# Products of field rows formed from a PSUM copy of the plain rows, in a three-layer feature-interaction kernel

## The chip, the cores and the metric

One NeuronCore of a Trainium2 chip runs the whole program. The metric is the device time of one execution in microseconds (us), taken from the first to the last instruction with what lies around them. Engines are named as in the profile: PE is TensorE, whose weight loads (PEld) are shown apart from its matmuls, DVE is VectorE, ACT is ScalarE, POOL is GpSimd, SP is SyncE, which here only issues transfers. SBUF is the working memory, PSUM the memory of eight banks (512 fp32 values in each of 128 partitions) that matmuls write.

## The reference

A batch of 1024 examples has 39 fields (rows) of 16 numbers. Three layers follow each other. Each forms all products of an original field row with a row of the layer before, and takes 128 weighted sums of them; the output of a layer is the sum over the 16 numbers.

```python
def _cin_layer(X0, Xi, W, b):
    Wr = W.reshape(H, F0_, Fi)
    return jnp.einsum('hjk,bjd,bkd->bhd', Wr, X0, Xi) + b[None, :, None]
X0 = embedded_features            # (1024, 39, 16)
Xi = X0
for W, b in Ws:                   # three layers, 128 outputs each
    Xi = _cin_layer(X0, Xi, W, b)
    res.append(Xi.sum(axis=2))
return jnp.concatenate(res, axis=1)
```

## The kernel before, in words

The 1024 x 16 columns are worked through in 32 **steps** of 512 columns. A step has four **tiles** of 128 columns (8 examples), and 16 tiles, so four steps, are a **group**. Three pieces of work run at once in a step g.

**First layer of step g+1.** `form_z` (L420, on DVE) multiplies the plain field rows, slot 0 of the input buffer `xa`, by shifted copies of them, slots 1 to 6, and writes 128 x 512 products to the PSUM bank `z`. There are six such products and a seventh, smaller one (L425) of two slots of its own. ACT rounds `z` to `z_h` (`round_z`, L341), DVE takes the rest `z_l = z - z_h` (`low_z`, L436), and PE multiplies both parts with the parts of the weights into the bank `x1_ps` (`sum_products`, three matmuls, one for the seventh product). There is one `z` bank, so each `form_z` waits for the `low_z` ahead of it. At the end of the step `x1_ps` is rounded to `x1_h` (ACT, L345) and `x1_l` (DVE, L442), and DVE sums it for the output (L447).

**Second layer of step g.** For each tile PE makes ten **chunks** of up to four fields (`layer1`, three matmuls of 512 columns, L253 to L255), each in one of four PSUM banks `y`. A chunk is then weighed by the examples' own field values: even chunks by ACT (four ACTIVATEs to `acc_a` or `prod`), odd ones by DVE (four operations onto `acc_d`). PE starts the chunk four places on when the bank is free. POOL adds what ACT left (four additions of 128 x 512, then three smaller ones) and so makes `x2`. Chunks are counted through a step, 0 to 39, and the engines' programs are written against this count: `FORM_AT` = 0, 4, ... 24 are the places of `form_z`, `ROUND_AT` and `LOW_AT` lie one and two behind, `SUM_AT` six behind, `X1_AT` is 32, `OUT0_AT` is 39. Each engine takes such a piece of work ahead of its own first chunk at or past that place.

**Third layer.** Two tiles behind, PE makes 320 columns of pair sums (`pair_sums`, L290, bank `pair_ps`), which ACT copies to `pair` (`save_pair`, L370). Once a group, in chunks 18 to 23 of its first step, PE makes 78 matmuls more of the group before (`layer2`, L301, bank `r_ps`), and DVE saves these (`save_out2`, L479), ahead of its chunk 23.

Each engine runs its own list in order and waits on counting semaphores. SP loads `xa` of step g+2 (L203) when the first layer's sums of step g are done, at the start of step g.

Of the kernel before, what the change touches and what calls it, by code (L numbers as in the profile page):

```python
# [65 lines left out]
SUM_AT = [r + 6 for r in FORM_AT]  # L66
X1_AT = SUM_AT[-1] + 2
OUT0_AT = X1_AT + 7


PAIR_AT, SAVE_AT = 4, 6
# [25 lines left out]
def cin_kernel(nc, x_all, x_row, w0a, w0b, w1, w2, b0, b1, b2, out):  # L97
    with ExitStack() as ctx:
# [6 lines left out]
        def sem(name):  # L105
            return ctx.enter_context(nc.semaphore(name))
# [1 line left out]
        y = [psum(f"y{b}", [P, CJ, HID]) for b in range(BANKS)]  # L108
        z = psum("z", [P, STEP])
        x1_ps = psum("x1_ps", [P, STEP])  # L110
        pair_ps = psum("pair_ps", [P, TILE_B, JX])
        r_ps = psum("r_ps", [P, GROUP_B])

        w0_a = sb("w0_a", [P, ZT, HID])
        w0_b = sb("w0_b", [P, ZT, HID])
# [45 lines left out]
        s_w1l = sem("s_w1l")  # L161
        s_b = sem("s_b")

        s_z = sem("s_z")
        s_zh = sem("s_zh")
        s_zl = sem("s_zl")
# [83 lines left out]
        @block.tensor  # L250
        def _(pe):
            def split_matmul(out_, w_h, w_l, m_h, m_l, start, stop):
                pe.matmul(out_, w_h, m_h, start=start, stop=False)  # L253
                pe.matmul(out_, w_h, m_l, start=False, stop=False)  # L254
                return pe.matmul(out_, w_l, m_h, start=False, stop=stop)  # L255

            def sum_products(g, t):
                par = (g + t) % 2
                pe.wait_ge(s_zl, ZT * g + t + 1)
                if t == 0 and g > 0:  # L260
                    pe.wait_ge(s_out0, g)
                if t < FULL:
                    split_matmul(x1_ps[:, :], w0_h[:, t, :], w0_l[:, t, :], z_h[par][:, :], z_l[par][:, :],
                                 t == 0, False).then_inc(s_sum0, 1)
                else:
                    pe.matmul(x1_ps[:, :], w0_l[0:LAST_ROWS, t, :], z_h[par][0:LAST_ROWS, :],  # L266
                              start=False, stop=True).then_inc(s_sum0, 1)

            def layer1(tile, c):
                q = tile * CHUNKS + c  # L270
                if q >= BANKS:
                    before, chunk = (q - BANKS) // CHUNKS, (q - BANKS) % CHUNKS
                    if chunk in ACT_CHUNKS:
                        pe.wait_ge(s_act, act_through(before, chunk))
                    else:
                        pe.wait_ge(s_dve, dve_through(before, chunk))
                par, t = tile // TILES % 2, tile % TILES
                js, cols = fields_of(c), slice(t * P, t * P + P)
                bank = bank_of(tile, c)
                split_matmul(y[bank][:, 0:js.stop - js.start, :], x1_h[par][:, cols], x1_l[par][:, cols],  # L280
                             w1_h[:, js, :], w1_l[:, js, :], True, True).then_inc(s_y[bank], 1)

            def pair_sums(tile):
                par, t = tile // TILES % 2, tile % TILES
                if t == 0:
                    pe.wait_ge(s_diag[par], DIAG_LOADS * (tile // TILES // 2 + 1))
                pe.wait_ge(s_x2, tile + 1)
                if tile > 0:
                    pe.wait_ge(s_pair_sb, tile)
                pe.matmul(pair_ps[:, :, :], x2[tile % 2][:, :], diag[par][:, t, :, :],  # L290
                          start=True, stop=True).then_inc(s_pair, 1)

            def layer2(i, js):
                if js.start == 0:
                    pe.wait_ge(s_pair_sb, GROUP_TILES * (i + 1))
                    if i > 0:
                        pe.wait_ge(s_out2, i)
                    else:
                        pe.wait_ge(s_w2, 16)
                for j in range(js.start, js.stop):  # L300
                    last = pe.matmul(r_ps[:, :], w2_s[:, j, :], pair[:, j, :],  # L301
                                     start=(j == 0), stop=(j == FIELDS - 1))
                if js.stop == FIELDS:
                    last.then_inc(s_r, 1)

            pe.wait_ge(s_w0h, 1)
            pe.wait_ge(s_w0l, 1)
            for t in range(ZT):
                if t == FULL:
                    pe.wait_ge(s_w0h, 3)  # L310
                sum_products(0, t)
            for tile in range(NTILES):
                g, t = tile // TILES, tile % TILES
                if t == 0:
                    pe.wait_ge(s_x1l, g + 1)
                for c in range(CHUNKS):
                    r = t * CHUNKS + c
                    if r in SUM_AT and g + 1 < NSTEPS:
                        sum_products(g + 1, SUM_AT.index(r))
                    if c == PAIR_AT and tile >= 2:  # L320
                        pair_sums(tile - 2)
                    n = tile % GROUP_TILES * CHUNKS + c - R_FROM
                    if tile >= GROUP_TILES and 0 <= n < R_CHUNKS:
                        layer2(tile // GROUP_TILES - 1,
                               slice(n * FIELDS // R_CHUNKS, (n + 1) * FIELDS // R_CHUNKS))
                    if tile == 0:
                        pe.wait_ge(s_w1l, c + 1)
                    layer1(tile, c)
            pair_sums(NTILES - 2)
            pair_sums(NTILES - 1)  # L330
            layer2(NGROUPS - 1, slice(0, FIELDS))

        @block.scalar
        def _(act):
            def round_z(g, t, z=z[:, :]):
                par = (g + t) % 2
                act.wait_ge(s_z, ZT * g + t + 1)
                if g > 0 or t > 1:
                    act.wait_ge(s_sum0, ZT * g + t - 1)
                rows = slice(0, P if t < FULL else LAST_ROWS)  # L340
                act.activation(z_h[par][rows, :], z[rows, :], ACT.Copy).then_inc(s_zh, 1)  # L341

            def round_x1(g):
                act.wait_ge(s_sum0, ZT * g + ZT)
# [52 lines left out]
            for tile in range(NTILES):  # L397
                g, t = tile // TILES, tile % TILES
                if t == 0:
                    act.wait_ge(s_xn[g % 2], 16 * (g // 2 + 1))  # L400
                for c in ACT_CHUNKS:
                    r = t * CHUNKS + c
                    if g + 1 < NSTEPS:
                        for k in range(ZT):
                            if r == own_chunk(ACT_CHUNKS, ROUND_AT[k]):
                                round_z(g + 1, k)
                        if r == own_chunk(ACT_CHUNKS, X1_AT):
                            round_x1(g + 1)
                    if c == SAVE_AT and tile >= 2:
                        if tile == 2:  # L410

                            act.wait_ge(s_w1l, CHUNKS)
                        save_pair(tile - 2)
                    weigh(tile, c)
# [4 lines left out]
        def _(dve):  # L419
            def form_z(g, t, z=z[:, :]):  # L420
                x = xa[g % 2]
                if t < FULL:
                    step = dve.tensor_tensor(z, x[:, 1 + t, :], x[:, 0, :], ALU.mult)  # L423
                else:
                    step = dve.tensor_tensor(z[0:LAST_ROWS, :], x[0:LAST_ROWS, 1 + FULL, :],  # L425
                                             x[0:LAST_ROWS, 2 + FULL, :], ALU.mult)
                step.then_inc(s_z, 1)
# [75 lines left out]
            for tile in range(NTILES):  # L503
# [4 lines left out]
                for c in DVE_CHUNKS:  # L508
                    r = t * CHUNKS + c
                    if g + 1 < NSTEPS:  # L510
                        for k in range(ZT):
                            if r == own_chunk(DVE_CHUNKS, LOW_AT[k]):
                                low_z(g + 1, k)
                        for k in range(ZT):
                            if r == own_chunk(DVE_CHUNKS, FORM_AT[k]):
                                if k == 0:
                                    dve.wait_ge(s_x[(g + 1) % 2], 16 * ((g + 1) // 2 + (g + 1) % 2))
                                dve.wait_ge(s_zl, ZT * (g + 1) + k)
                                form_z(g + 1, k)
                        if r == own_chunk(DVE_CHUNKS, X1_AT + 1):  # L520
                            low_x1(g + 1)
                        if r == own_chunk(DVE_CHUNKS, OUT0_AT):
                            sum_out0(g + 1)
                    if i >= 0 and (u, c) == (1, 7):
                        save_out1(i)
                    if i >= 0 and (u, c) == (2, 3):
                        if i == 0:
                            dve.wait_ge(s_b, 2)
                        save_out2(i)
                    weigh(tile, c)  # L530
# [81 lines left out]
```

## Time and profile before

| | |
|---|---|
| time, median of 3 runs | 1195.35 us (1194.69 to 1196.35) |
| the profiled execution's own time | 1196.66 us |
| its span, first to last instruction | 1194.9 us |
| busy: PE / DVE / POOL / ACT | 98% / 86% / 82% / 76% |
| weight loads on PE | 80% |
| mean granted clock of TensorE | 0.993 of full |

The profile is of one execution. The time of that execution is 1.8 us more than its span. The ends of matmuls are modelled and neighbours overlap in the list, so PE's busy share alone doesn't tell whether it is late: the distance from the start of one matmul to the start of the next does. In names the profile leaves buffer numbers out, so `x1_ps` reads as x_ps, `x1_h` as x_h, `w1_h` as w_h. An operation's row shows start, duration, engine, line and what is written and read.

### The profile page before, as it was taken

The page shows a single profiled execution, that of the slowest core. Times are in us where ns is not written, and L with a number is a line of the kernel's source. Part 1 is how long each engine was busy: PE and PEld are TensorE (multiplying, and loading weights), DVE is VectorE, ACT ScalarE, POOL GpSimd, SP SyncE. Part 2 cuts the span into 40 slices and gives each one's busy share as a digit, 9 for nine tenths or more (in the row PEclk, how much of TensorE's full clock was granted, in tenths as well). Part 3 has the DMA queues.
Part 4 walks back from the last instruction along what each step waited for, and adds up shares of the span by engine and source line. Part 5 has one row for each costly group of instructions (what it writes and reads, how often), then busy time and mean ns, then how long its engine had stood idle before and what let it go on. Part 6 is the DMA issues. An engine that isn't in the chain of part 4 may idle for free.

```text
span 1194.9 us, 20407 instructions
## 1 busy us (share of the span) xinstructions
PE 1165.6 (98%) x5328; PEld 952.2 (80%) x5328; DVE 1029.4 (86%) x2965; ACT 905.6 (76%) x2958; POOL 983.3 (82%) x912
## 2 busy tenths in 40 slices
PE   4999999999999999999999999999999999999996
PEld 2888888788887888788887888888888788887885
DVE  5999996999879998899979999799996999969972
ACT  4888885788768886788857888588885788857882
POOL 4989996899868997789978899689896899968983
PEclk9999999999999999999999999999999999999998
DMA  8322221122221122221122221122220222202001
GB/s 299 154 86 86 86 84 38 51 86 85 86 83 27 63 86 85 83 85 33 57 86 84 84 85 44 46 85 85 84 85 3 86 86 86 84 12 76 7 1 53
DMA packets 32837, 89.73 MB, mean 75 GB/s; under 512 B 22096, under 2 KB 26448, under 8 KB 28496
## 3 DMA queue, kind: packets, MB, share of 16 engines
q1 hardware_dynamic: 32000, 87.45, 20.3%
q10 hardware_dynamic: 720, 0.98, 0.3%
q8 instruction: 42, 0.69, 0.2%
q14 instruction: 75, 0.61, 0.2%
HBM read 86.84 MB, written 1.57 MB: 74 GB/s over the span
## 4 chain that ended last, share of the span: by engine, by line
PE 93%; DVE 4%; issue 1%; DMA 1%; POOL 1%; ACT 0%; POOLq 0%; ACTq 0%; DVEq 0%
PE y L253 23%; PE y L255 23%; PE y L254 23%; PE r_ps L301 6%; PE pair_ps L290 6%; PE x_ps L253 4%; PE x_ps L255 4%; PE x_ps L254 4%; DVE acc_d L467 2%; DVE z L423 1%; PE x_ps L266 1%; DMA w_b<-w0b 1%; POOL acc_a L541 1%; DVE z_l L436 1%; DVE out L447 0%
## 5 line engine op out<-in xcount | busy, mean ns | idle before, releaser
L541 POOL TENSOR_TENSOR acc_a<-acc_a,prod 128x512 f32<-128x512 f32 x512 | 694.7, 1357 | 131.1 <-ACT prod L361 82.6
L361 ACT ACTIVATE prod<-y,xn 128x128 f32<-128x128 f32 x2048 | 584.7, 374 | 171.8 <-PE y L255 142.7
L467 DVE SCALAR_TENSOR_TENSOR acc_d<-y,xn,acc_d 128x128 f32<-128x128 f32 x2176 | 616.4, 341 | 69.9 <-PE y L255 66.5
L253 PE MATMUL y<-w_h,x_h 128*128 128x512 f32 (+1 forms) x1280 | 534.3, 417 | 2.7 <-DVE x_l L442 1.7
L255 PE MATMUL y<-w_h,x_l 128*128 128x512 f32 (+1 forms) x1280 | 498.2, 389 | 0.0
L254 PE MATMUL y<-w_l,x_h 128*128 128x512 f32 (+1 forms) x1280 | 497.5, 389 | 0.0
L253 PEld LDWEIGHTS y<-w_h,x_h 128*128 128x128 f32 x1280 | 241.3, 189 | 67.7 <-DVE acc_d L467 11.2
L254 PEld LDWEIGHTS y<-w_l,x_h 128*128 128x128 f32 x1280 | 241.9, 189 | 54.8
L255 PEld LDWEIGHTS y<-w_h,x_l 128*128 128x128 f32 x1280 | 240.9, 188 | 50.5
L361 ACT ACTIVATE acc_a<-y,xn 128x128 f32<-128x128 f32 x512 | 146.6, 370 | 34.3 <-PE y L255 28.9
L423 DVE TENSOR_TENSOR z<-xa 128x512 f32<-128x512 f32 x189 | 171.2, 906 | 0.2
L341 ACT ACTIVATE z_h<-z 128x512 fp32r<-128x512 f32 (+1 forms) x221 | 133.6, 604 | 49.1 <-DVE z L423 39.5
L436 DVE TENSOR_TENSOR z_l<-z,z_h 128x512 fp32r<-128x512 f32 x189 | 127.7, 676 | 0.4 <-ACT z_h L341 0.4
L541 POOL TENSOR_TENSOR acc_a<-acc_a 128x256 f32<-128x256 f32 x128 | 106.3, 830 | 10.0
L541 POOL TENSOR_TENSOR acc_a<-acc_a,acc_d 128x256 f32<-128x256 f32 x128 | 96.1, 751 | 18.7 <-DVE acc_d L467 0.5
L290 PE MATMUL pair_ps<-diag,x 128*128 128x320 f32 x256 | 90.4, 435 | 6.6 <-POOL x L541 6.6
L253 PE MATMUL x_ps<-z_h,w_h 128*128 128x512 f32 x192 | 78.0, 406 | 16.0 <-DVE z_l L436 16.0
L541 POOL TENSOR_TENSOR x<-acc_a 128x128 f32<-128x128 f32 x128 | 75.1, 587 | 18.5 <-POOL acc_a L541 0.4
L301 PEld LDWEIGHTS r_ps<-pair,w_s 128*128 128x128 f32 x624 | 78.3, 196 | 4.5 <-ACT pair L370 1.5
L467 DVE SCALAR_TENSOR_TENSOR acc_d<-y,xn,b_row 128x128 f32<-128x128 f32 x128 | 44.3, 346 | 43.2 <-PE y L255 43.1
L301 PE MATMUL r_ps<-pair,w_s 128*128 128x128 f32 x624 | 78.8, 280 | 0.5 <-ACT pair L370 0.5
L255 PE MATMUL x_ps<-z_h,w_l 128*128 128x512 f32 x192 | 76.5, 398 | 0.0
(34 smaller groups left out, 518.8 us busy)
## 6 DMA issues: line engine op xcount, KB each, us to landing
xa<-x_all SPq DMA_DIRECT2D x31, 2304.0 KB, 8.6
diag<-x_row SPq DMA_DIRECT2D x256, 10.0 KB, 2.0
xn<-x_row SPq DMA_DIRECT2D x32, 80.0 KB, 8.0
w_s<-w SPq DMA_DIRECT2D x1, 2496.0 KB, 14.4
pair<-w SPq DMA_DIRECT2D x9, 256.0 KB, 15.4
out<-out SPq DMA_DIRECT2D x3, 512.0 KB, 2.6
xa<-x_all SPq DMA_DIRECT2D x1, 1024.0 KB, 10.5
xa<-x_all SPq DMA_DIRECT2D x1, 768.0 KB, 7.7
```

Of the source, the lines that this page charges most:

```text
L253: pe.matmul(out_, w_h, m_h, start=start, stop=False)
L254: pe.matmul(out_, w_h, m_l, start=False, stop=False)
L255: return pe.matmul(out_, w_l, m_h, start=False, stop=stop)
L266: pe.matmul(x1_ps[:, :], w0_l[0:LAST_ROWS, t, :], z_h[par][0:LAST_ROWS, :], start=False, stop=True).then_inc(s_sum0, 1)
L290: pe.matmul(pair_ps[:, :, :], x2[tile % 2][:, :], diag[par][:, t, :, :], start=True, stop=True).then_inc(s_pair, 1)
L301: last = pe.matmul(r_ps[:, :], w2_s[:, j, :], pair[:, j, :], start=(j == 0), stop=(j == FIELDS - 1))
L341: act.activation(z_h[par][rows, :], z[rows, :], ACT.Copy).then_inc(s_zh, 1)
L361: last = act.activation(dst[:, s, :], y[bank][:, s, :], ACT.Copy, scale=xn[g % 2][:, t, CJ * c + s:CJ * c + s + 1])
L423: step = dve.tensor_tensor(z, x[:, 1 + t, :], x[:, 0, :], ALU.mult)
L436: dve.tensor_tensor(low[rows, :], z[rows, :], z_h[par][rows, :].bitcast(F32), ALU.subtract).then_inc(s_zl, 1)
L467: step = dve.scalar_tensor_tensor(out=acc, in0=y[bank][:, s, :], scalar=x, in1=acc if f else b1_row[:, :], op0=ALU.mult, op1=ALU.add)
L541: return pool.tensor_tensor(out_, in0, in1, ALU.add)
```

## The change

A new PSUM bank, `x_ps`, holds the plain field rows of a step. ACT copies slot 0 of `xa` there once a step (`plain_x`): for step g+2 ahead of chunk 30 of step g, and for step 1 ahead of its very first chunk. The six full `form_z` of every step but the first then read `x_ps` and one slot of `xa` instead of two slots of `xa`; the seventh is as it was. To free a bank, the pair sums and the third layer's sums share one bank, `third` (320 and 128 of its 512 columns). PE therefore waits, once a group, for DVE's `save_out2` before it writes the next pair sums.

```diff
+PLAIN_AT = FORM_AT[-1] + 6
...
-        pair_ps = psum("pair_ps", [P, TILE_B, JX])
-        r_ps = psum("r_ps", [P, GROUP_B])
+        third = psum("third", [P, STEP])
+        pair_ps = third[:, 0:TILE_B * JX].rearrange("k (b j) -> k b j", j=JX)
+        r_ps = third[:, TILE_B * JX:TILE_B * JX + GROUP_B]
+        x_ps = psum("x_ps", [P, STEP])
...
                 if tile > 0:
                     pe.wait_ge(s_pair_sb, tile)
+                if tile > 0 and tile % GROUP_TILES == 0:
+                    pe.wait_ge(s_out2, tile // GROUP_TILES)
...
+            def plain_x(g):
+                act.wait_ge(s_x[g % 2], 16 * (g // 2 + g % 2))
+                act.wait_ge(s_z, ZT * g)
+                act.activation(x_ps[:, :], xa[g % 2][:, 0, :], ACT.Copy).then_inc(s_xp, 1)
...
+                    if g == 0 and r == 0:
+                        plain_x(1)
+                    if g + 2 < NSTEPS and r == PLAIN_AT:
+                        plain_x(g + 2)
...
-                    step = dve.tensor_tensor(z, x[:, 1 + t, :], x[:, 0, :], ALU.mult)
+                    step = dve.tensor_tensor(z, x_ps[:, :] if g else x[:, 0, :], x[:, 1 + t, :], ALU.mult)
...
                                 if k == 0:
                                     dve.wait_ge(s_x[(g + 1) % 2], 16 * ((g + 1) // 2 + (g + 1) % 2))
+                                    dve.wait_ge(s_xp, g + 1)
```

ACT, around chunk 30 of a step. Before, after two chunks weighed into `prod2` and `prod3`, chunk 30 (`acc_a1`) and the rounding of `x1_ps` follow:

```order
L361 ACTIVATE prod3<-y0,xn0 128x128 [waits s_y0,s_chain]
L361 ACTIVATE prod3<-y0,xn0 128x128 x3
L361 ACTIVATE acc_a1<-y2,xn0 128x128 [waits s_y2,s_x2]
L361 ACTIVATE acc_a1<-y2,xn0 128x128 x3
L345 ACTIVATE x1_h1<-x1_ps,b0_s 128x512 [waits s_sum0]
```

The changed kernel, at the same place:

```order
L376 ACTIVATE prod3<-y0,xn0 128x128 [waits s_y0,s_chain]
L376 ACTIVATE prod3<-y0,xn0 128x128 x3
L356 ACTIVATE x_ps<-xa0 128x512 [waits s_z,s_x0]
L376 ACTIVATE acc_a1<-y2,xn0 128x128 [waits s_y2,s_x2]
L376 ACTIVATE acc_a1<-y2,xn0 128x128 x3
L360 ACTIVATE x1_h1<-x1_ps,b0_s 128x512 [waits s_sum0]
```

The copy is one instruction more in ACT's list, between chunk 28 and chunk 30; nothing else has moved there.

DVE, at the start of a step. Before, the step's first product stands between the end of the last chunk of the old step (`acc_d1`) and the first of the new (`acc_d0`):

```order
L447 TENSOR_REDUCE out0<-x1_ps 128x32
L467 SCALAR_TENSOR_TENSOR acc_d1<-y3,xn1,acc_d1 128x128 [waits s_dve,s_y3]
L467 SCALAR_TENSOR_TENSOR acc_d1<-y3,xn1,acc_d1 128x128 [waits s_dve] x2
L423 TENSOR_TENSOR z<-xa1 128x512 [waits s_zl,s_x1,s_xn0]
L467 SCALAR_TENSOR_TENSOR acc_d0<-y1,xn0,b1_row 128x128 [waits s_y1,s_x2]
```

The changed kernel, at the same place:

```order
L466 TENSOR_REDUCE out0<-x1_ps 128x32
L486 SCALAR_TENSOR_TENSOR acc_d1<-y3,xn1,acc_d1 128x128 [waits s_dve,s_y3]
L486 SCALAR_TENSOR_TENSOR acc_d1<-y3,xn1,acc_d1 128x128 [waits s_dve] x2
L442 TENSOR_TENSOR z<-x_ps,xa1 128x512 [waits s_xp,s_zl,s_x1,s_xn0]
L486 SCALAR_TENSOR_TENSOR acc_d0<-y1,xn0,b1_row 128x128 [waits s_y1,s_x2]
```

The order is the same; the product reads another bank and has one wait more, on the copy.

PE, at chunk 23 of a group's first step, where the third layer's matmuls end. Before, chunk 23 (`y3`) and the next pair sums follow:

```order
L301 MATMUL r_ps<-pair,w2_s 128x128 x7
L253 MATMUL y3<-w1_h,x1_h0 128x512 [waits s_dve]
L254 MATMUL y3<-w1_l,x1_h0 128x512
L255 MATMUL y3<-w1_h,x1_l0 128x512
L290 MATMUL pair_ps<-diag0,x2_0 128x320 [waits s_pair_sb,s_x2,s_diag0]
```

The changed kernel, at the same place:

```order
L310 MATMUL third<-pair,w2_s 128x128 x7
L259 MATMUL y3<-w1_h,x1_h0 128x512 [waits s_dve]
L260 MATMUL y3<-w1_l,x1_h0 128x512
L261 MATMUL y3<-w1_h,x1_l0 128x512
L299 MATMUL third<-diag0,x2_0 128x320 [waits s_pair_sb,s_out2,s_x2,s_diag0]
```

No matmul has moved; the pair sums have gained the wait on `s_out2`.

## Rows read from the trace of the kernel before

**Rows 1.** The profile's page: span, and busy time of PE.

```profile
span 1194.9 us, 20407 instructions
PE 1165.6 (98%) x5328; PEld 952.2 (80%) x5328; DVE 1029.4 (86%) x2965; ACT 905.6 (76%) x2958; POOL 983.3 (82%) x912
```

**Rows 2.** Timeline of PE's matmuls, a stretch of step 13: start, duration, engine, line.

```profile
505.45 0.40 PE L254 MATMUL y<-w_l,x_h 128*128 128x512 f32 x1
505.68 0.40 PE L255 MATMUL y<-w_h,x_l 128*128 128x512 f32 x1
506.09 0.50 PE L253 MATMUL y<-w_h,x_h 128*128 128x512 f32 x1
506.43 0.39 PE L254 MATMUL y<-w_l,x_h 128*128 128x512 f32 x1
```

**Rows 3.** Timeline of SP's queue: loads of xa, one at each step's start.

```profile
495.06 0.33 SPq L203 DMA_DIRECT2D xa<-x_all  x1
...
530.17 0.33 SPq L203 DMA_DIRECT2D xa<-x_all  x1
```

**Rows 4.** Windows of steps 13, 14: length, busy PE, PEld, DVE, ACT, POOL; PEclk, DMA.

```profile
494.34:529.45 35.11, 34.96 (x149) 27.06 (x148) 33.99 (x93) 27.36 (x93) 30.00 (x28) 1.00 0.21 73
529.45:563.15 33.70, 33.70 (x149) 27.52 (x149) 30.86 (x93) 28.18 (x94) 30.50 (x29) 1.00 0.21 76
```

**Rows 5.** Waits within step 13: engine, for whom; us in total, times, longest.

```profile
PEld y L253 <- DVE acc_d L467: 1.9, 4, 0.6
```

**Rows 6.** Waits from 45 to 1165 us, the same columns.

```profile
PEld y L253 <- DVE acc_d L467: 11.2, 24, 0.6
```

**Rows 7.** Timeline of DVE and POOL at the start of step 13.

```profile
495.62 1.29 POOL L541 TENSOR_TENSOR acc_a<-acc_a,prod 128x512 f32<-128x512 f32 x1
495.72 1.75 DVE L423 TENSOR_TENSOR z<-xa 128x512 f32<-128x512 f32 x1
...
496.99 1.06 POOL L541 TENSOR_TENSOR acc_a<-acc_a 128x256 f32<-128x256 f32 x1
```

**Rows 8.** Timeline of DVE at the start of step 14.

```profile
530.84 0.69 DVE L423 TENSOR_TENSOR z<-xa 128x512 f32<-128x512 f32 x1
```

**Rows 9.** Groups by line and form: count, then busy us, mean ns, idle before.

```profile
L423 DVE TENSOR_TENSOR z<-xa 128x512 f32<-128x512 f32 x189 | 171.2, 906 | 0.2
L436 DVE TENSOR_TENSOR z_l<-z,z_h 128x512 fp32r<-128x512 f32 x189 | 127.7, 676 | 0.4 <-ACT z_h L341 0.4
L425 DVE TENSOR_TENSOR z<-xa 102x512 f32<-102x512 f32 x32 | 26.2, 820 | 0.1
L375 ACT ACTIVATE w_h<-pair 128x512 fp32r<-128x512 f32 x9 | 5.3, 623 | 0.3 <-DMA pair<-w 0.3
L487 DVE TENSOR_TENSOR w_l<-w_a,w_h 128x896 fp32r<-128x896 f32 x1 | 1.1, 1093 | 0.4 <-ACT w_h L383 0.4
```

**Rows 10.** Timeline of ACT and PE, chunks 30 to 34 of step 14.

```profile
556.76 1.15 ACT L361 ACTIVATE acc_a<-y,xn 128x128 f32<-128x128 f32 x4 [0.32 <-PE y L255]
...
560.08 1.14 ACT L361 ACTIVATE prod<-y,xn 128x128 f32<-128x128 f32 x4 [0.56 <-PE y L255]
...
558.89 0.64 PE L253 MATMUL y<-w_h,x_h 128*128 128x512 f32 x1
```

**Rows 11.** Timeline of DVE at chunk 3 of step 0, idle before in brackets.

```profile
31.04 1.13 DVE L467 SCALAR_TENSOR_TENSOR acc_d<-y,xn,acc_d 128x128 f32<-128x128 f32 x4 [0.68 <-PE y L255]
```

**Rows 12.** Timeline of PE and DVE where the third layer's sums are saved.

```profile
481.03 0.35 DVE L479 TENSOR_SCALAR out<-r_ps,b 128x128 f32<-128x128 f32 x1 [2.50 <-PE r_ps L301]
...
481.52 0.70 PE L290 MATMUL pair_ps<-diag,x 128*128 128x320 f32 x2
```

**Rows 13.** Timeline of DVE from chunk 25, PE at chunk 31, step 14.

```profile
552.46 1.13 DVE L467 SCALAR_TENSOR_TENSOR acc_d<-y,xn,acc_d 128x128 f32<-128x128 f32 x4 [0.19 <-PE y L255]
...
554.54 2.10 DVE L467 SCALAR_TENSOR_TENSOR acc_d<-y,xn,acc_d 128x128 f32<-128x128 f32 x7 [0.22 <-PE y L255]
...
556.50 0.40 PE L253 MATMUL y<-w_h,x_h 128*128 128x512 f32 x1
```

More of the change, by code:

```diff
@@ L162, in cin_kernel @@
         s_b = sem("s_b")
+        s_xp = sem("s_xp")
         s_z = sem("s_z")
```

## The prediction, before the run

> **What bounds the kernel now.** I read four views, from coarse to fine: the page, the timeline of PE, the windows of single steps, and the chain of waits inside one step.
>
> The page says that PE is busy for 1165.6 of 1194.9 us [rows 1]. Since matmuls overlap in that list, I looked at the distance from start to start. Undisturbed, 512 columns take 0.23 us (505.45 to 505.68). One such distance in [rows 2] is longer: the next matmul starts at 506.09, 0.41 later, and the one behind it another 0.34 later. So this one stall costs 0.18 + 0.11 = 0.29 us. Everything that is not such a stall is PE's own work, which the change leaves as it is: the same matmuls in the same order. The whole question is how many stalls there are, and who causes them.
>
> The loads of `xa` mark the steps. Step 13 lasts 530.17 - 495.06 = 35.11 us [rows 3], and step 14 33.70 us with the same work [rows 4]. The windows show the difference: in step 13 DVE is busy for 33.99 of 35.11 us, in step 14 for 30.86 of 33.70, while POOL and ACT do no more work in one than in the other. In step 13, 4 weight loads of PE wait for DVE's weighing of a chunk, that is for a `y` bank to come free [rows 5]. Over the whole stretch behind the start there are 24 of these waits [rows 6]; at 4 a step that is 6 steps. Step 13 follows a step with the third layer's matmuls (12), and so, I take it, do the others. PE loses 35.11 - 33.70 = 1.41 us in each, **6 x 1.41 = 8.5 us in all**, and almost nothing elsewhere.
>
> Why is DVE late in them? In the timeline the first product of step 13 takes 1.75 us, that of step 14 0.69 [rows 7, 8]. POOL began an addition at 495.62 that lasts 1.29, to 496.91. The product begins at 495.72 and ends at 497.47, about 0.56 behind POOL's end; POOL's next addition begins at 496.99 and takes 1.06. So the two hardly overlap: a product of two SBUF operands waits until POOL's running addition is through, and then POOL waits for it. The mean of the 189 full products is 906 ns [rows 9]; against 0.69 that is 189 x 0.216 = 41 us of DVE's time.
>
> The Trainium skill has the rule behind it (GPSIMD Engine Reference, section Specifications): GpSimd shares its SBUF interfaces with VectorE, with contention where a VectorE instruction has two SBUF inputs. The trace agrees, 1.75 us against 0.69.
>
> **The change, part by part.**
>
> *Products from PSUM.* Six of seven products a step read one SBUF operand. No row shows a DVE product that both reads and writes PSUM. The nearest is `low_z`: same size, one operand from PSUM, one from SBUF, output to SBUF, 676 ns in the mean of 189 [rows 9], though POOL is as busy beside it. The lower bound is this 0.68 us. The upper bound is that reading and writing PSUM don't go side by side, and the 512 elements are paid once more: an element costs (1093 - 690) / (896 - 512) = 1.05 ns (L487 in [rows 9], against 0.69 in [rows 8]), so 0.68 + 0.54 = 1.22 us. I take 0.69, because the product that writes PSUM from two SBUF operands costs no more than `low_z`, which writes SBUF. In a step like 13 the first product alone then gives back 1.75 - 0.69 = 1.06 us. DVE's time in such a step falls to that of step 14 or less, 30.9 us in 33.7, and nothing holds PE. **Term: -8.5 us.**
>
> A rule of the Trainium skill speaks against it (VectorE: DVE Perf Modes, section on the TRN2 errata): an instruction from PSUM has a fixed part of 120 cycles, from SBUF 58, so 62 more, an estimated 0.065 us at 0.96 GHz. By it a product would take an estimated 0.755 us and DVE would gain some 0.4 us less over six products, which the 2.8 us that it has free would take up. The row of `low_z` (676 ns, from PSUM) shows none of it.
>
> *The copy on ACT.* 31 ACTIVATEs of 128 x 512 from SBUF to PSUM. No row has this direction. Nearest is SBUF to SBUF, 623 ns [rows 9]; a cheaper one would change nothing, as it is hidden; the upper bound is POOL's 1.29 for the same size [rows 7], the dearest of any engine. I take 0.62, the same engine's. It stands ahead of chunk 30. ACT was idle there for 0.32 us, and again for 0.56 us two chunks on [rows 10], so chunk 30 is late by about 0.3 and the delay is gone before 560.08. Queued behind the copy are chunk 30 and the rounding of `x1_ps`. PE wants the bank of chunk 30 at 558.89, while ACT has been done with it since 556.76 + 1.15 = 557.91: 0.98 us of cover. Cost nothing. At 1.29 us chunk 30 would be late by 0.97, past the 0.98 less some 0.15 that the weight load wants ahead: 0.14 us in each of 31 steps, 4.3 us, and each 0.1 us beyond costs 3.1 more. Its own waits (the load of two steps on, issued at 530.17 [rows 3], 26 us before; the seventh product, which ACT has rounded by then) are over when it gets there. The next reader is DVE, ten chunks later.
>
> *The first copy* stands ahead of ACT's chunk 0, where the weights have just been rounded. It delays the first product and DVE's chunk 1 by less than 1 us. DVE is idle for 0.68 us ahead of chunk 3 [rows 11]. Cost nothing, at most the 0.3 us that such a delay may exceed it by.
>
> *The shared bank.* Seven times PE's pair sums wait for DVE's save of the third layer's sums. The save runs from 481.03 to 481.38, and the pair sums start at 481.52 [rows 12], but their weights would like to load some 0.2 us before. DVE has been waiting 2.50 us for these sums, so it isn't late. Cost 0 to 0.1 us each, up to 0.7; I take 0.1 in all.
>
> **Sum.** The profiled execution took 1196.66 us, 1.76 more than its span of 1194.9. 1196.66 - 8.5 + 0.1 = 1188.3. It lies 1.31 above the median of the runs, 1195.35; by the same difference the median becomes **1186.9 us** (0.7% less).
>
> **Rivals.**
>
> *Partly given back at the seventh product.* L425 still multiplies two SBUF operands. It now takes 0.82 us in the mean [rows 9], so seldom waits. With POOL slowed less, POOL's additions shift, and this product may meet one in every step. The most seen is 1.06 us of waiting. DVE has 0.19 us idle ahead of chunk 25 and 0.22 ahead of chunk 27, whose last of four operations ends near 555.7, while PE takes that bank at 556.50 [rows 13]: 0.8, less some 0.15 for the weight load. That is 0.19 + 0.22 + 0.65 = 1.06 of cover, just enough. If 0.15 us a step gets through in 25 steps, 3.8 us are given back: 1190.7.
>
> *No relief.* A product with one SBUF operand might wait for POOL as well. Then everything stays: 1195.4. Against it, `low_z` has 676 ns in the mean with POOL busy for 82% of the span.
>
> *Slower: the PSUM-to-PSUM product is dear.* At 1.22 us each, six products take 6 x 0.53 = 3.2 us more than at 0.69, and 33.99 - 30.86 = 3.1 us is what DVE has more to do in step 13 than in step 14 [rows 4]. So all steps become like step 13: 25 more at +1.41 us give +35 on 1195.4, or 1231. It decides from about 1.0 us a product; below that, six times 0.3 us more stay within DVE's free 2.8 us a step.
>
> **How the numbers follow.** Forecast 0.77 (own range 1185.3 to 1188.6), partly given back 0.09, no relief 0.08, slower 0.06. The range reaches from 1185.3 (the runs of before spread by 1.66 us, so as much below) to 1190.7, the second case; the copy's upper bound, 1191.2, lies just outside and is the least likely of the costs. What a measurement of this kernel can tell from no change is 0.2%, 2.4 us. Faster 0.86, the same 0.08, slower 0.06.
>
> **What would show it.** In the profile of the changed kernel: the product from `x_ps` at 0.68 to 0.70 us in the mean, its longest near its shortest; no waits of PE's weight loads for DVE's weighing; steps of 33.7 us, but for those with the third layer's matmuls, which stay; POOL's additions shorter in the mean; ACT's copy near 0.62. The seventh product may well be longer than before. I am wrong if products stay at 0.9 (no relief) or reach 1.0 (slower), if a wait of PE for DVE appears at chunk 31 in every step, or a wait for ACT at chunk 34.

## The result, and the profile after

The changed kernel takes 1188.74 us in the median of 5 runs (1188.24 to 1190.14), the kernel before 1196.22 us in the median of 5 (1194.69 to 1196.35). The ratio is 0.9944, with a 95% interval of 0.9933 to 0.9955: 0.56% faster, 7.5 us by the medians. The profiled execution took 1188.42 us, its span is 1186.6.

The page of the changed kernel, its first lines, which answer to [rows 1]:

```profile
span 1186.6 us, 20506 instructions
PE 1159.3 (98%) x5328; PEld 954.7 (80%) x5328; DVE 1005.7 (85%) x2965; ACT 916.2 (77%) x2989; POOL 921.1 (78%) x912
```

PE has the same matmuls. POOL is busy for 62 us less with the same 912 additions, and ACT has 31 instructions more.

The groups by line and form in the changed kernel (busy us, mean ns, idle before), against [rows 9]:

```profile
L442 DVE TENSOR_TENSOR z<-x_ps,xa 128x512 f32<-128x512 f32 x186 | 127.8, 687 | 1.6 <-ACT x_ps L356 1.6
L455 DVE TENSOR_TENSOR z_l<-z,z_h 128x512 fp32r<-128x512 f32 x189 | 128.4, 680 | 0.4 <-ACT z_h L350 0.4
L444 DVE TENSOR_TENSOR z<-xa 102x512 f32<-102x512 f32 x32 | 43.7, 1364 | 0.1
L356 ACT ACTIVATE x_ps<-xa 128x512 f32<-128x512 f32 x31 | 19.2, 619 | 0.0
L561 POOL TENSOR_TENSOR acc_a<-acc_a,prod 128x512 f32<-128x512 f32 x512 | 663.6, 1296 | 185.1 <-ACT prod L376 147.8
```

A product from the PSUM copy takes 687 ns in the mean, where two SBUF operands took 906. POOL's large additions have fallen to 1296 ns, the 1.29 us of an undisturbed one [rows 7]. The seventh product, left with two SBUF operands, has gone up from 820 to 1364 ns.

The loads of `xa` mark the steps again, here steps 13, 14 and 15, against [rows 3]:

```profile
492.36 0.33 SPq L209 DMA_DIRECT2D xa<-x_all  x1
...
526.07 0.33 SPq L209 DMA_DIRECT2D xa<-x_all  x1
...
559.78 0.33 SPq L209 DMA_DIRECT2D xa<-x_all  x1
```

Step 13 now takes 33.71 us, like step 14. The start of step 13 in the timeline of POOL and DVE, against [rows 7]:

```profile
492.95 1.29 POOL L561 TENSOR_TENSOR acc_a<-acc_a,prod 128x512 f32<-128x512 f32 x1
493.03 0.69 DVE L442 TENSOR_TENSOR z<-x_ps,xa 128x512 f32<-128x512 f32 x1
```

This is the same meeting: POOL has begun its addition 0.08 us ahead of the product, 0.10 us in the kernel before. There the product waited and took 1.75 us. Here the two run side by side, 0.69 and 1.29.

The waits from 45 to 1165 us, PE's own, against [rows 6]:

```profile
PEld third L299 <- issue: 1.8, 7, 0.3
```

None of the 24 waits for DVE is left. The 7 that are new ("issue": the profile shows nothing that they wait for) are the pair sums at the shared bank. The windows of steps 13 and 12 in the changed kernel, with the columns of [rows 4]:

```profile
491.65:525.36 33.71, 33.71 (x149) 27.52 (x148) 31.28 (x93) 28.37 (x95) 28.12 (x29) 1.00 0.21 76
449.14:491.65 42.51, 42.51 (x226) 36.16 (x226) 31.18 (x95) 28.34 (x95) 28.43 (x29) 1.00 0.17 61
```

Step 12, with the third layer's matmuls, took 42.44 us before:

```profile
451.90:494.34 42.44, 42.44 (x227) 36.24 (x226) 32.84 (x95) 28.17 (x94) 30.14 (x29) 1.00 0.17 61
```

The span is 8.3 us shorter. Taken apart by the start of PE's first matmul of chunk 0 in each step, that comes out so. Six long steps (5, 9, 13, 17, 25, 29) of 35.10 to 35.15 us have become 33.71: -8.47 us. Seven third-layer steps take 0.07 us more each, the first of them 0.15: +0.60. What lies before step 1 is 0.15 shorter, what lies behind step 30 0.3 shorter.

### The profile page after: what moved, and what is told of

The parts are those of the page before. It is cut to its first block, busy times and chain, and to the rows that moved or that the text cites. A ratio compares the mean times of both kernels' runs of the same rounds, so it can differ in the third digit from the quotient of the medians.

```text
span 1186.6 us, 20506 instructions
## 1 busy us (share of the span) xinstructions
PE 1159.3 (98%) x5328; PEld 954.7 (80%) x5328; DVE 1005.7 (85%) x2965; ACT 916.2 (77%) x2989; POOL 921.1 (78%) x912
## 4 chain that ended last, share of the span: by engine, by line
PE 94%; POOL 3%; DMA 1%; DVE 1%; issue 1%; ACT 0%; POOLq 0%; ACTq 0%; DVEq 0%
PE y L261 23%; PE y L259 23%; PE y L260 23%; PE third L310 6%; PE third L299 6%; PE x_ps L259 4%; PE x_ps L261 4%; PE x_ps L260 4%; POOL acc_a L561 3%; DMA w_b<-w0b 1%; PE x_ps L272 1%; POOL x L561 0%; DVE z_l L455 0%; ACT z_h L350 0%; ACT prod L376 0%
## 5 line engine op out<-in xcount | busy, mean ns | idle before, releaser
L561 POOL TENSOR_TENSOR acc_a<-acc_a,prod 128x512 f32<-128x512 f32 x512 | 663.6, 1296 | 185.1 <-ACT prod L376 147.8
L442 DVE TENSOR_TENSOR z<-x_ps,xa 128x512 f32<-128x512 f32 x186 | 127.8, 687 | 1.6 <-ACT x_ps L356 1.6
L561 POOL TENSOR_TENSOR acc_a<-acc_a 128x256 f32<-128x256 f32 x128 | 94.1, 735 | 10.0
L299 PE MATMUL third<-diag,x 128*128 128x320 f32 x256 | 91.0, 437 | 6.3 <-POOL x L561 6.3
L310 PEld LDWEIGHTS third<-pair,w_s 128*128 128x128 f32 x624 | 78.3, 196 | 4.5 <-ACT pair L385 1.5
L310 PE MATMUL third<-pair,w_s 128*128 128x128 f32 x624 | 78.8, 280 | 0.5 <-ACT pair L385 0.5
L260 PE MATMUL x_ps<-z_l,w_h 128*128 128x512 f32 x192 | 76.1, 396 | 0.0
```

The lines of the kernel that those rows point to most:

```text
L310: last = pe.matmul(r_ps[:, :], w2_s[:, j, :], pair[:, j, :], start=(j == 0), stop=(j == FIELDS - 1))
L442: step = dve.tensor_tensor(z, x_ps[:, :] if g else x[:, 0, :], x[:, 1 + t, :], ALU.mult)
L561: return pool.tensor_tensor(out_, in0, in1, ALU.add)
```

## The experiments

Ten kernels and two repeats of the changed one. Each was timed with the kernel before on the same chip, whose median was 1195.4, 1196.2, 1196.3 and 1196.6 us in the four series.

**The copy in SBUF.** Everything of the change stays, but the copy lies in SBUF:

```diff
-        x_ps = psum("x_ps", [P, STEP])
+        x_ps = sb("x_cp", [P, STEP])
```

> The plain rows are copied to a tile in SBUF instead of the PSUM bank; the added copy on ACT, the added waits and the shared bank all stay. Theory A (a product of two SBUF operands and a POOL addition exclude each other, and only the PSUM operand ends that): products at about 0.9 us in the mean as before, 24 or so waits of PE's weight loads for DVE, 5 to 7 steps of 35.1 us; time as before or up to 1 us more, 1196 to 1198. Theory B (the gain comes from the shifted order and the waits, or from a copy of its own being read): products and time like the changed kernel's, 1188 to 1190.

Measured: 1198.86 us (10 runs, 1197.65 to 1199.24), ratio to before 1.0024 [1.0015, 1.0033]. Its products and its waits from 45 to 1165 us:

```profile
L442 DVE TENSOR_TENSOR z<-x_cp,xa 128x512 f32<-128x512 f32 x186 | 171.2, 921 | 1.6 <-ACT x_cp L356 1.6
```

```profile
PEld y L259 <- DVE acc_d L486: 12.0, 26, 0.6
```

The products are as long as before, the six long steps are back (35.08 to 35.13 us, with 24 of the 26 waits; the other two fall in step 0), and so is the time. Theory B falls: neither the copy, nor the waits, nor the order of the instructions gives anything. The median is even 3.5 us above that of the kernel before beside it, and 0.9 above what the expectation allowed. The profiles account for 2.3 of it: 0.6 in the third-layer steps, 1.35 in step 0, where PE now waits for DVE three times, 1.1 us in all, and 0.4 at the end. Most of the rest is that the profiled execution of the kernel before, 1196.66 us, lies 1.3 above the 1195.4 of this series.

**The shared bank alone.** The kernel before with the bank and the wait, without the copy:

```diff
-        pair_ps = psum("pair_ps", [P, TILE_B, JX])
-        r_ps = psum("r_ps", [P, GROUP_B])
+        third = psum("third", [P, STEP])
...
+                if tile > 0 and tile % GROUP_TILES == 0:
+                    pe.wait_ge(s_out2, tile // GROUP_TILES)
```

> The shared bank and PE's added wait alone, on the kernel before; no copy, products as before. Theory A: products at 0.9 us, the long steps stay; steps with the third layer's matmuls 42.51 instead of 42.44 us as in the changed kernel, so 7 x 0.07 = 0.5 us more than before, 1196 to 1197.5. Rival (the wait lets DVE and POOL start the next step in another phase, and that is the gain): the 35.1 us steps are gone, 1188 to 1190.

Measured: 1196.59 us (11 runs, 1195.17 to 1197.74), ratio 1.0007 [0.9998, 1.0016]. In the profile products take 893 ns, five steps are long, and the third-layer steps take 42.51 us (the first 42.59). The bank gives nothing and costs what it costs in the changed kernel, 0.6 us by the profile, which the times can't tell from nothing.

The step that is not long here is step 9, of 33.69 us. POOL and DVE at its start:

```profile
350.95 1.90 POOL L544 TENSOR_TENSOR acc_a<-acc_a,prod 128x512 f32<-128x512 f32 x1
```

```profile
351.01 0.69 DVE L426 TENSOR_TENSOR z<-xa 128x512 f32<-128x512 f32 x1
```

POOL's addition is recorded 0.06 us ahead of the product, not 0.08 to 0.10, and here it is POOL that waits: 1.90 us for the addition, 0.69 for the product.

**Only the first product from PSUM.**

```diff
-                    step = dve.tensor_tensor(z, x_ps[:, :] if g else x[:, 0, :], ...
+                    step = dve.tensor_tensor(z, x_ps[:, :] if g and t == 0 else x[:, 0, :], ...
```

> Of the six full products of a step only the first reads the PSUM copy. Theory A1 (the one long wait of the first product, 1.06 us, tips the step; with it gone DVE is in time and the later products cost what they do in a step like 14): steps of 33.7 us throughout, time within 1 us of the changed kernel, 1188 to 1190. Rival A2 (the waits of all seven add up, 3.1 us in a long step, of which the first is a third): a part of the stalls stays in steps behind a third-layer step, 0.3 to 0.9 us of the 1.41, time 1191 to 1194.

Measured: 1189.57 us (5 runs, 1188.36 to 1190.36), ratio 0.9947 [0.9935, 0.996]. Its products, those of two SBUF operands first, and its steps 13 and 14 by the loads:

```profile
L442 DVE TENSOR_TENSOR z<-xa 128x512 f32<-128x512 f32 x158 | 122.7, 777 | 0.2
...
L442 DVE TENSOR_TENSOR z<-x_ps,xa 128x512 f32<-128x512 f32 x31 | 21.5, 693 | 1.6 <-ACT x_ps L356 1.6
```

```profile
493.75 0.33 SPq L209 DMA_DIRECT2D xa<-x_all  x1
...
527.46 0.33 SPq L209 DMA_DIRECT2D xa<-x_all  x1
```

All steps from 1 on take 33.71 us, or 42.51 with the third layer. So the change of one of the six products is enough for the whole gain (A1), though the other five still meet POOL's additions. They cost DVE time that it has.

**All but the first from PSUM.** The counterpart, `if g and t > 0`.

> The counterpart of the kernel in which only the first of a step's six full products reads the PSUM copy, which had no long step: here the other five read it and the first reads two SBUF slots as in the kernel before. Theory A1 (the first product's wait for POOL's addition is what tips a step): in steps in which it happens, the first product takes about 1.75 us, DVE's chunk 1 is late by 1.06 us and PE waits for it once, about 0.3 us; with the later products at 0.69 DVE is then in time again. So either no or one wait a long step, up to 6 or 7 of them, steps of 34.0 instead of 35.1 us: 1189 to 1192. Rival A3 (once DVE is late it stays late by the later products' own accord): 4 waits a step, steps of 35.1, 1196.

Measured: 1190.07 us (5 runs, 1189.85 to 1190.7), ratio 0.9949 [0.9936, 0.9963]; the changed kernel beside it on the same chip: 1188.53 us. Its waits from 45 to 1165 us, and its step 13:

```profile
PEld y L259 <- DVE acc_d L486: 2.7, 6, 0.5
```

```profile
492.88 0.33 SPq L209 DMA_DIRECT2D xa<-x_all  x1
...
526.88 0.33 SPq L209 DMA_DIRECT2D xa<-x_all  x1
```

One wait in each of the same six steps, at chunk 5, which are 34.0 us long: 0.3 instead of 1.41 us. With its first product at 1.73 to 1.75 us DVE is late once. With the later ones at 0.69 it is in time again by chunk 9. A1's forecast came, A3's did not. Read with the kernel above, the two kinds of product share the loss: the first one's wait alone costs PE 0.3 us a step, and only with the later ones' waits behind it do the 1.41 us come about. The first product from PSUM takes all of it away, the other five alone 1.1 of 1.41.

**POOL's additions cut short.** In the kernel before, POOL's four large additions work on 32 of 512 columns, which leaves out a part of the second layer's sums:

```diff
-                    add(whole, whole, prod[k][:, :, :], chained + k).then_inc(s_chain, 1)
+                    add(acc_a[par][:, :, 0:8], acc_a[par][:, :, 0:8], prod[k][:, :, 0:8], chained + k)...
```

> The kernel before with POOL's four large additions a tile cut to 32 of 512 columns, so that part of the second layer's sums is left out; everything else, DVE's products of two SBUF operands too, as before. Theory A (POOL's large additions are the other party): products 0.69 to 0.75 us in the mean, no wait of PE for DVE, steps of 33.7 us, 8 us faster than before: 1187 to 1189. Rival (DVE's products are long for a reason of their own, the two SBUF reads or the transfers): products stay at 0.9 us and the time at 1196.

Measured: 1183.1 us (4 runs, 1183.03 to 1184.2), ratio 0.9897 [0.9882, 0.9912]. There is no wait of PE for DVE from 45 us on, and steps take 33.71 us. So POOL's additions are the other party. The products still take 778 ns in the mean, more than I expected, since POOL's smaller additions of 256 columns are all there: most of the long products meet one of these, and take about 1.2 us. And the time is 4 us below the expected range. The end of PE's work, first in the kernel before, then in this one:

```profile
1178.34 1.43 PE L290 MATMUL pair_ps<-diag,x 128*128 128x320 f32 x2 [6.65 <-POOL x L541]
```

```profile
1166.08 0.81 PE L290 MATMUL pair_ps<-diag,x 128*128 128x320 f32 x2 [3.15 <-POOL x L541]
```

PE waits for the last tile's additions, one after the other on POOL, 6.65 us before and 3.15 here. That had nothing to do with the change, but is the longest wait of PE behind its start.

**No third layer.** The kernel before, of whose third layer only the first and the last field's matmuls are left:

```diff
                 for j in range(js.start, js.stop):
+                    if 0 < j < FIELDS - 1:
+                        continue
```

> The kernel before with 37 of 39 matmul pairs of the third layer left out in each group, so that a group's first step is as long as the others; the third layer's output is not the reference's. The long steps come right behind the third-layer steps, in which DVE and POOL catch up. Theory A with phase: without those steps POOL never gets to begin an addition just ahead of the first product, so no step of 35.1 us; products at 0.8 us in the mean; no waits of PE for DVE behind the start. Time 1195 - 8.5 - 8 x 8.2 = about 1121. Rival (long steps come every fourth step for another reason, such as the loads): the waits stay at 24 and the time is about 1130.

Measured: one run, 1120.67 us. The steps behind a group's first are all of 33.7 us (step 1, behind step 0, 33.83), so it does take the third-layer step to set up a long one. The expectation of no waits missed: 8 of 0.3 us at most are left, 2.3 in all, and the groups' first steps take about 34.3 us, part of which is the matmuls that stayed.

**The pair sums one chunk later.** The changed kernel, with the pair sums that wait for the save moved behind the next chunk:

```diff
-                    if c == PAIR_AT and tile >= 2:
+                    if c == PAIR_AT + (tile % GROUP_TILES == 2 and tile > 2) and tile >= 2:
```

> The changed kernel, with the first pair sums of each group (the ones that wait for the third layer's sums to be saved) made one chunk later. Theory: the 0.07 us that each of 7 third-layer steps has more than before is this wait; they go back from 42.51 to 42.44 us, 0.5 us less in all, too little for the times to show, visible in the steps: 1188 to 1190. Rival (the 0.07 us are a cost of two sums sharing a bank, not of the wait): steps stay at 42.51.

Measured: 1189.32 us (5 runs, 1188.39 to 1189.58), ratio 0.9935 [0.9923, 0.9948]. Step 12:

```profile
449.43:491.89 42.46, 42.46 (x227) 36.25 (x226) 31.20 (x95) 28.41 (x93) 28.45 (x29) 1.00 0.17 61
```

42.46 instead of 42.51, against 42.44 before, and the wait is gone from the profile. So it is the wait that costs, and 0.05 of the 0.07 us come back. In the times this can't be seen.

**Three copies on ACT.** The changed kernel with two copies more, to unused SBUF tiles:

```diff
                 act.activation(x_ps[:, :], xa[g % 2][:, 0, :], ACT.Copy).then_inc(s_xp, 1)
+                if g > 1:
+                    for n in range(2):
+                        act.activation(spare[2 * (g % 2) + n][:, :], xa[g % 2][:, 0, :], ACT.Copy)
```

> The changed kernel with two copies more on ACT, to unused SBUF tiles, behind the one to PSUM ahead of chunk 30. One copy left 0.90 us between ACT's end with chunk 30 and PE's start on its bank (0.98 before). Theory (the copy is hidden by ACT's idle time, and the cover ends there): two more of 0.53 us from start to start use 1.06; PE then waits about 0.3 us in each of some 29 steps, 1197 to 1200. Rival (the cover is larger, since ACT's idle time further on and ahead takes it up): 1189 to 1192.

Measured: 1199.14 us (10 runs, 1197.58 to 1201.09), ratio 1.0021 [1.0012, 1.0031]. The waits from 45 to 1165 us:

```profile
PEld y L260 <- ACT prod L380: 11.6, 30, 0.4
PEld y L260 <- ACT acc_a L380: 9.1, 30, 0.3
PEld y L260 <- DVE acc_d L490: 7.7, 30, 0.3
```

The steps without the third layer take 34.06 us, 0.35 more (all but the last, which has no copy), through waits for ACT and, behind it, DVE. One copy is hidden; three are not, and the cover is about as large as read from the rows. With the two spare copies ACT's delay is enough to lose more than the change gained.

**The seventh product from PSUM too**, by reading `x_ps` for its first operand; it then multiplies other rows.

```diff
-                    step = dve.tensor_tensor(z[0:LAST_ROWS, :], x[0:LAST_ROWS, 1 + FULL, :],
+                    step = dve.tensor_tensor(z[0:LAST_ROWS, :], x_ps[0:LAST_ROWS, :] if g else ...
```

> The changed kernel with the seventh, smaller product also reading the PSUM copy: it multiplies other rows, so the first layer's sums are not the reference's. In the changed kernel this product takes 1.36 us in the mean, for it meets a POOL addition in nearly every step, and DVE's chunk 27 leaves PE only 0.38 us. Theory (PE has no stall left, so nothing is to be gained): product 0.68 us, steps 33.7 as they are, time the same within 1 us, 1188 to 1190. Rival (the late chunk 27 costs something that the step lengths hide): 1 us or more faster.

Measured: 1189.62 us (4 runs, 1188.54 to 1190.43), ratio 0.9939 [0.9925, 0.9953]. The seventh product takes 688 ns instead of 1364, and no step from 1 on is shorter. As expected, nothing is to be gained.

**The changed kernel again.**

> The changed kernel unaltered, beside the one above on the same chip, to see how far its runs spread. Its start is the part that differed between the profiles so far (1.3 us in step 0, by where TensorE's granted clock fell to 1.2 GHz). Expected 1188 to 1190.5, with steps 1 to 30 as in its first profile to 0.1 us, and step 0 between 34.2 and 35.5 us.

Measured: 1188.53 us (5 runs, 1187.87 to 1189.14), ratio 0.9934 [0.9922, 0.9947]. Step 0 took 34.67 us, the third-layer steps 42.51 to 42.59, all others 33.71.

**A shorter end.** What the light additions pointed at: the changed kernel with the pair sums one chunk later, and with the last tile's additions shared, POOL making the first and DVE the other six.

```diff
+            tile = NTILES - 1
+            for k in range(1, NA - 1):
...
+                dve.tensor_tensor(whole, whole, prod[k][:, :, :], ALU.add).then_inc(s_fin, 1)
+            dve.tensor_tensor(half, half, acc[:, 2:4, :], ALU.add).then_inc(s_fin, 1)
+            dve.tensor_tensor(half, half, rest[:, :, :], ALU.add).then_inc(s_fin, 1)
+            dve.tensor_tensor(x2[tile % 2][:, :], acc[:, 0, :], acc[:, 1, :], ALU.add).then_inc(s_x2, 1)
...
-                for k in range(NA - 1):
+                for k in range(NA - 1 if tile < NTILES - 1 else 1):
```

> A version meant to be faster than both: the changed kernel with the first pair sums of a group one chunk later, and the additions of the very last tile shared. The kernel with light additions was 5 us faster than the changed one, all of it at the end, where PE waits for POOL's serial additions of the last tile (6.33 us in the changed kernel). Here POOL makes only the first of the seven, and DVE, which has nothing left to do, the other six. DVE is free at 1163.97 us of the changed kernel's span, and a product of two SBUF operands takes it 0.69 us where POOL's addition takes 1.29: 3 x 0.69, two of half the size at about 0.43 and one of a quarter at 0.3, with the waits between them about 3.6 us, so x2 is ready near 1167.6 instead of 1169.98. Expected 2.4 us at the end and 0.4 us in the third-layer steps less than the changed kernel: 1185 to 1187, against 1188 to 1190. If DVE's additions meet POOL's or cost as much as POOL's, no gain: 1188 to 1190.

> The changed kernel unaltered once more, beside the version with the shorter end on the same chip, for a fair comparison of the two: 1188 to 1190.

Measured: 1184.65 us (4 runs, 1183.94 to 1185.61), ratio to before 0.9905 [0.989, 0.992]; the changed kernel beside it 1189.14 us (1188.88 to 1190.67). It beats both, by 4.5 us the changed kernel, more than the 2.8 forecast. PE's last waits, first in the changed kernel, then in this one:

```profile
1170.04 1.44 PE L299 MATMUL third<-diag,x 128*128 128x320 f32 x2 [6.33 <-POOL x L561]
1172.00 11.17 PE L310 MATMUL third<-pair,w_s 128*128 128x128 f32 x78 [0.53 <-ACT pair L385]
```

```profile
1166.31 1.44 PE L300 MATMUL third<-diag,x 128*128 128x320 f32 x2 [3.93 <-DVE x L570]
1168.27 10.42 PE L311 MATMUL third<-pair,w_s 128*128 128x128 f32 x78 [0.53 <-ACT pair L386]
```

The wait is 2.40 us shorter, as expected. The third-layer steps are 42.46 us, 0.4 less in all. The last matmuls take 0.75 us less: behind PE's wait the granted clock is 0.50, the lower level of 1.2 GHz, for 4.6 us of them in the changed kernel and for 3.1 here. That makes 3.6 us which the edit gave. The profile shows another 0.9 in step 0, 33.36 us against 34.27 in the changed kernel beside it; the granted clock at the start differs there (last section), so this is rather luck than the edit.

## Why the prediction was right, point by point

**Which steps lose, and to whom.** 8.5 us were to come from six steps that PE spends waiting for DVE; 8.47 us did. That the six steps follow third-layer steps I had taken from one of them. The steps bear it out, and the kernel without most of the third layer has no long step. But not every such step is long: step 21 was not, and the shared bank alone had five. In the kernel before, POOL's addition began 0.08 to 0.10 us ahead of the first product in the long steps. In step 21 DVE got there first, by 0.19 us:

```profile
785.64 0.69 DVE L423 TENSOR_TENSOR z<-xa 128x512 f32<-128x512 f32 x1
```

```profile
785.83 1.63 POOL L541 TENSOR_TENSOR acc_a<-acc_a,prod 128x512 f32<-128x512 f32 x1
```

Step 21 has the same order with the copy in SBUF, with the shared bank alone and in the changed kernel; why it differs from the others is open. Step 9 with the shared bank alone was a matter of some 0.02 us. Part of the spread of the kernel before may be such a draw, at 1.41 us a step, but that is not shown.

**The product from PSUM.** 0.69 us forecast, 0.687 measured, longest 0.700. The upper bound of 1.22 us, reading and writing PSUM one after the other, did not come. The Trainium skill (VectorE: DVE Perf Modes, section on the TRN2 errata) gives an instruction from PSUM 120 cycles of fixed part and one from SBUF 58; with these 62 cycles more the product would take an estimated 0.755 us. They don't show: 0.687 us was measured, against 0.69 with two SBUF operands undisturbed. The measurement decides.

**Exclusion, not slowing.** That a two-operand product and POOL's addition hardly overlap held, and both sides were shown: take the second SBUF operand away (the change) or the additions (the light ones), and the waits go; put the copy in SBUF, and they are back. The Trainium skill (GPSIMD Engine Reference, section Specifications) names contention for VectorE instructions with two SBUF inputs. The runs agree: 687 ns with one, 921 with two, beside the same additions.

**The first product's 1.06 us.** They came back, and were more telling than I used them for: shortening that one operation is enough for the whole gain. I had the sum over all products, 3.1 us of DVE's time, as the thing that matters.

**The copy on ACT.** 0.62 forecast, 0.619 measured, hidden. In step 14 of the changed kernel ACT's end with chunk 30 lies 0.90 us ahead of PE's start on the bank, 0.98 before, so it is 0.08 us later and not the 0.3 I worked out. The cover was real: three copies break it.

**The shared bank: mis-sized.** I took 0.1 us in all, with 0 to 0.7 as bounds; it is 0.60. The place around the save in step 12 of the changed kernel, to be set beside [rows 12]:

```profile
478.26 0.35 DVE L498 TENSOR_SCALAR out<-third,b 128x128 f32<-128x128 f32 x1 [2.50 <-PE third L310]
...
478.73 0.30 PEld L299 LDWEIGHTS third<-diag,x 128*128 128x128 f32 x2 [0.24 <-issue]
478.76 0.78 PE L299 MATMUL third<-diag,x 128*128 128x320 f32 x2
```

The save ends at 478.61, and the weights load at 478.73, 0.12 us later. In the kernel before the same load begins with the matmul ahead of it:

```profile
481.29 0.39 PE L255 MATMUL y<-w_h,x_l 128*128 128x512 f32 x1
```

```profile
481.29 0.42 PEld L290 LDWEIGHTS pair_ps<-diag,x 128*128 128x128 f32 x2
```

Here that matmul starts at 478.53, so the load is 0.20 us late, of which 0.07 reach the step's length. I had seen that the weights want to load just ahead of the save's end, and still took next to nothing for it.

**The seventh product.** This rival's mechanism came, in nearly all steps: 1364 ns in the mean. Its price did not. In step 14 of the changed kernel, with its 1.62 us:

```profile
547.50 1.62 DVE L444 TENSOR_TENSOR z<-xa 102x512 f32<-102x512 f32 x1
...
550.91 1.90 DVE L486 SCALAR_TENSOR_TENSOR acc_d<-y,xn,acc_d 128x128 f32<-128x128 f32 x7
```

```profile
552.42 0.40 PE L259 MATMUL y<-w_h,x_h 128*128 128x512 f32 x1
```

Chunk 27, the first four of the seven operations in the second row, is done near 552.0, and PE takes its bank at 552.42. The cover of 0.8 us [rows 13] has shrunk to 0.4 and held, and the kernel that frees this product too is no faster.

**The sum.** 1186.9 us forecast, 1188.74 measured: 0.7% against 0.56% less. 0.5 us is the shared bank. Another 0.9 is that the median of before is 1196.22 over five runs, where I had 1195.35 from three. The rest, 0.5, is less than runs differ. For the profiled execution I had 1188.3 us on the way, and it took 1188.42. That this agrees to 0.1 is luck in part: the bank cost 0.5 more, and the span's start and end were 0.45 us shorter, for which the sum had no term.

## What to carry to other kernels

When an engine that isn't the bound is late only in some steps, compare a long step with a short one and find the first instruction that differs: here one operation of 1.75 instead of 0.69 us decided. With it short, the other five cost nothing; with it long, they made a loss of 1.41 us a step out of 0.3. A VectorE product of two SBUF tensors beside a busy GpSimd is priced by what GpSimd has just begun; one operand in PSUM ended that here, where a bank was to be had for 0.6 us and the copy on ACT for nothing. What the light additions showed is worth as much: leaving work out to test one theory laid open PE's longest wait behind the start, at the very end. The version that shortened it was 4.5 us faster, of which 3.6 are accounted for by the edit.

## What the runs showed of the hardware that I had not expected

A product of two SBUF operands and an addition of POOL exclude each other by who comes first: with POOL first the product takes 1.75 us, with DVE first 0.69 and POOL waits. In the first product of a step the line lies between a recorded lead of POOL's of 0.06 us, where POOL waits (step 9 with the shared bank alone), and one of 0.08, where the product does. The price is what is left of POOL's addition less 0.13 us: the product that met 1.19 us of it took 1.06 us longer. The products of the kernel before that found POOL at work on an operation begun earlier, 172 of 221 with the smaller seventh ones, all fit this to 0.01 us.

Step 0 took 33.4 to 35.7 us in the profiles. The window from 26.5 to 32 us, first in the changed kernel (step 0: 34.24 us), then in the one with the seventh product from PSUM (35.37), then in the one with the shorter end (33.36), whose edit does not touch step 0:

```profile
26.50:32.00 5.50, 5.50 (x18) 4.39 (x19) 3.90 (x13) 4.96 (x16) 5.50 (x5) 0.70 0.76 265
```

```profile
26.50:32.00 5.50, 5.50 (x14) 4.25 (x14) 3.06 (x11) 4.30 (x13) 5.50 (x6) 0.51 0.86 312
```

```profile
26.50:32.00 5.50, 5.29 (x21) 3.83 (x22) 3.90 (x14) 5.50 (x18) 5.50 (x5) 1.00 0.78 265
```

The mean granted clock there was 0.70, 0.51 and 1.00: in part at 1.2 GHz in the first, nearly all in the second, and at the full 2.4 GHz in the third, with PE idle in parts ahead of it in all three. In these three, the lower the clock there, the longer step 0. That fits a good part of the 1 to 2 us by which runs of one kernel differ; what sets the moment at which the clock falls is open.
